# Gates in a 257th column of the scattered rows, bias rows made in block 0, and gathers that add in the DMA

**Trace summary.** The page is one execution under the profiler, slowest core; times in us unless marked ns, Lnnn a source line. Parts: engine busy times, 40 slices in busy tenths (PEclk is TensorE's granted clock), DMA queues, the critical chain, the costliest instruction groups (busy, mean ns, idle before and its releaser), DMA issues.

```text
span 1473.6 us, 17729 instructions
## 1 busy us (share of the span) xinstructions
PE 1266.0 (86%) x4990; PEld 919.5 (62%) x4990; DVE 1251.9 (85%) x1559; ACT 894.3 (61%) x1972; POOL 1174.7 (80%) x626
## 2 busy tenths in 40 slices
PE   3876677989988988989998997999989998989987
PEld 2552222777766857866776766775867676746556
DVE  6589989899979997989889997999889988977853
ACT  4543435676857666676767675776757574645531
POOL 0444868788999889987999889988999799987840
PEclk8567887999999998999999999999999999979989
DMA  5764455787597758975798768886888579466641
GB/s 176 248 225 139 147 180 174 259 247 221 172 341 246 221 153 254 295 257 181 211 308 246 231 183 283 257 274 186 262 275 269 173 208 307 146 201 214 207 129 54
DMA packets 151554, 322.68 MB, mean 219 GB/s; under 512 B 21384, under 2 KB 36112, under 8 KB 146080
## 3 DMA queue, kind: packets, MB, share of 16 engines
q1 hardware_dynamic: 132256, 269.77, 54.8%
q0 software_dynamic: 13056, 41.95, 12.3%
q10 hardware_dynamic: 6144, 9.83, 1.9%
HBM read 256.61 MB, written 39.71 MB: 201 GB/s over the span
## 4 chain that ended last, share of the span: by engine, by line
POOL 33%; issue 28%; PE 15%; DVE 6%; ACT 3%; DMA 0%; POOLq 0%; DVEq 0%; ACTq 0%
POOL hxc L793 16%; POOL dbu L782 11%; PE prod L1074 10%; DVE state L1481 4%; POOL hxc L801 2%; PE prod L1126 2%; PE prod L1269 1%; PE prod L1270 1%; POOL dt L814 1%; POOL dtu L821 1%; POOL slot_x L767 1%; ACT late L1040 1%; DVE hxc L1437 1%; ACT state L869 1%; POOL hxc L808 1%
## 5 line engine op out<-in xcount | busy, mean ns | idle before, releaser
L1481 DVE TENSOR_TENSOR_SCAN state<-state,carry,dbu 128x512 f32<-128x512 f32 x512 | 657.7, 1284 | 92.5 <-ACT state L869 57.3
L782 POOL TENSOR_TENSOR dbu<-dtu,bb 128x1024 f32<-128x1024 f32 x244 | 599.7, 2464 | 50.9 <-DVE state L1481 50.5
L793 POOL TENSOR_TENSOR hxc<-hxc 128x1024 f32<-128x1024 f32 x155 | 374.9, 2419 | 96.9 <-DVE hxc L1437 96.8
L869 ACT ACTIVATE state<-dt,par 128x512 f32<-128x512 f32 x512 | 352.7, 692 | 55.7 <-DVE hxc L1437 40.6
L1437 DVE TENSOR_TENSOR hxc<-state,cb 128x512 f32<-128x512 f32 x512 | 353.8, 691 | 36.8 <-DVE state L1481 1.0
L1074 PE MATMUL prod<-late 128*128 128x256 f32 x1136 | 273.7, 399 | 50.3 <-DMA late<-moe 29.2
L1074 PEld LDWEIGHTS prod<-late 128*128 128x128 f32 x1136 | 230.6, 206 | 89.6 <-issue 60.2
L1074 PE MATMUL prod<-xsT,late 128*128 128x256 f32 (+1 forms) x1280 | 264.8, 362 | 14.5 <-DVE xc L1504 6.6
L1074 PEld LDWEIGHTS prod<-xsT,late 128*128 128x128 f32 x1280 | 224.8, 194 | 56.1 <-issue 20.3
L1126 PE MATMUL prod<-hxc,ident 128*128 128x512 f32 x212 | 120.8, 703 | 34.0 <-DVE hxc L1437 27.8
L867 ACT COPY carry<-state 128x1 f32<-128x1 f32 x384 | 60.8, 158 | 141.9 <-DVE hxc L1437 134.0
(11 more groups left out here) (171 smaller groups left out, 1321.9 us busy)
## 6 DMA issues: line engine op xcount, KB each, us to landing
cb<-bc_rows SPq DMA_DIRECT2D x256, 256.0 KB, 4.5
bb<-bc_rows SPq DMA_DIRECT2D x244, 256.0 KB, 5.3
late<-moe SPq DMA_DIRECT2D x80, 512.0 KB, 5.6
late<-moe SPq DMA_DIRECT2D x40, 1024.0 KB, 6.6
hxc<-hxc POOLq DMA_DIRECT2D x36, 512.0 KB, 7.5
slot_x<-xc SPq DMA_DIRECT2D x18, 512.0 KB, 5.3
xs<-slot_x SPq DMA_DIRECT2D x31, 256.0 KB, 5.8
slot_y<-ys ACTq DMA_DIRECT2D x31, 256.0 KB, 5.4
```

What stands on the lines that cost most here:

```text
L782: nc.gpsimd.tensor_tensor(dbu[:, v % 3, :, :], dtu[:, n % 2, 2 * h:2 * h + 2, :], b, ALU.mult).then_inc(dbu_ready, 1)
L793: nc.gpsimd.tensor_tensor(hxc[:, to, :, :], hxc[:, to, :, :], hxc[:, piece, :, :], ALU.add).then_inc(summed, 1)
L869: nc.scalar.activation(state[:, k % STATES, :], dt[:, (2 * n + h) % 3, k % 2, :], ACT.Exp, scale=par[:, P_ALOG + col(k):P_ALOG + col(k) + ...
L1481: nc.vector.tensor_tensor_scan(state[:, k % STATES, :], state[:, k % STATES, :], dbu[:, v % 3, c, :], carry[:, n % 2, col(k):col(k) + 1], ...
```

**Old kernel.**

| what | before |
|---|---|
| time, median of 3 runs | 1469.25 us (1466.75 to 1470.96) |
| the profiled execution, its own time | 1475.34 us |
| its span | 1473.6 us |
| granted TensorE clock, mean | 0.913 |
| busy: PE, DVE, POOL, ACT | 1266.0, 1251.9, 1174.7, 894.3 us |

**Reference program.**

```python
xn = layernorm(x)                                  # x: 2 x 2048 x 256, 4096 tokens
s  = attn(xn)                                      # Mamba mixer and residual, then SiLU MLP (rmsnorm) and residual
# mixer: in_proj 256 -> 2*512, causal conv of 4 taps, silu, x_proj -> dt, B, C (16 states)
#        h = h * exp(dt*A) + dt*u*B over 2048 time steps;  y = sum over the states of h*C, + u*D, * silu(z); out_proj
# MoE on xn: 8 experts, hidden 1024, top 2
gate_weights = softmax(xn @ gate_w + gate_b)
topk_values, topk_indices = top_k(gate_weights, 2)
expert_out = relu(xn @ w1 + b1) @ w2 + b2          # per expert
ffn = sum over the two of topk_values * expert_out[topk_indices]
out = x + s * silu(ffn)
```

**Change tried.** The rows that are scattered get a 257th column with the gate: POOL writes the first choice's gates into the column, scatters all first choices, writes the second choice's gates (each half once its scatters have landed) and scatters the second choices. ACT multiplies an expert tile's output by that column when it moves it out of PSUM, so `slot_y` holds weighted rows. The bias part (gates times `b2`) of every token is computed on PE at steps 20 to 56 and stored to a new array in HBM, `bias_rows`. In the combination each group's buffer is first loaded from `bias_rows` (`LB`), and then gathers that add in the DMA put the first choice's rows on it and, when those have landed, the second choice's; four buffers instead of two. The diagonal matrices, their matmuls, the gate transposes of that stage and the additions of DVE are gone; ACT reads the buffer and writes its SiLU to PSUM. In the last block the matmuls of Z2 and Z3 stand 9 and 10 steps earlier for PE and 2 earlier for ACT, with DVE at the old steps.

```diff
-D_VECTOR = 5
-D_STEPS = [{"GA": M_TO + 1 + 7 * g, "MX": M_TO + 11 + 7 * g} for g in range(5)] + [
-    {"GA": NK + 2, "MX": NK + 16, "FI": NK + 25}, {"GA": NK + 10, "GT": NK + 18, "MX": NK + 19, "FI": NK + 26},
-    {"GA": NK + 17, "MX": NK + 51, "FI": NK + 59}]
+D_STEPS = [{"GA": M_TO + 1 + 7 * g, "MX": M_TO + 9 + 7 * g, "FI": M_TO + 12 + 7 * g} for g in range(5)] + [
+    {"GA": NK - 2, "MX": NK + 10, "FI": NK + 13}, {"GA": NK + 2, "MX": NK + 39, "FI": NK + 41},
+    {"GA": NK + 6, "MX": NK + 40, "FI": NK + 59}]
+BIAS_AT, BIAS_STEPS = 20, 5
...
-LATER = {"act": {"R": 1, "M": 1, "C": 1, "A": 2, ("MX", 5): 8, ("MX", 6): 5}, "dve": {"B": 2, "M": 1, "C": 1, "A": 0, "Z0": 2, "Z1": 2, "Z2": 2, "Z3": 2}, "pool": {"Y": 1, "A": 1},
+LATER = {"act": {"R": 1, "M": 1, "C": 1, "A": 2, "MX": 2, ("Z2", NB - 1): 8, ("Z3", NB - 1): 9}, "dve": {"B": 2, "M": 1, "C": 1, "A": 0, "Z0": 2, "Z1": 2, "Z2": 2, "Z3": 2, ("Z2", NB - 1): 11, ("Z3", NB - 1): 12}, "pool": {"Y": 1, "A": 1},
...
+    for g in range(NB):
+        at = BIAS_AT + BIAS_STEPS * g
+        out[at].append(("R", "BG", g))
+        out[at + 1] += [("R", "BI0", g), ("R", "BI1", g)]
...
+            if n == NB - 1 and name in ("Z2", "Z3"):
+                at = BASE_STEP + ("Z2", "Z3").index(name) - 2
...
-        out[at["GA"]].append(("D", "GA", g))
+        out[at["GA"] - (2 if g else 0)].append(("D", "LB", g))
         for i in range(2 * NT):
-            out[at["GA"] + (i * 7 // 8 if g < 5 else 0)].append(("D", "G%d" % i, g))
-        out[max(at["GA"], D_STEPS[g - 2].get("FI", D_STEPS[g - 2]["MX"] + 1) + 2) if g >= 2 else at["GA"]].append(("D", "LD", g))
-        out[at.get("GT", at["MX"] - 4)].append(("D", "GT", g))
+            out[at["GA"] + (i // 2 + i // NT * 2 if g < 5 else i // NT * 4)].append(("D", "G%d" % i, g))
+        out[max(at["GA"], D_STEPS[g - 2]["FI"] + 2) if g >= 2 else at["GA"]].append(("D", "LD", g))
         out[at["MX"]] += [("D", "MX0", g), ("D", "MX1", g)]
-        if g >= D_VECTOR:
-            out[at["MX"]] += [("D", "AD0", g), ("D", "AD1", g)]
-        fi = at.get("FI", at["MX"] + 1)
+        fi = at["FI"]
...
+                    sp.dma_start(b2, moe_b2).then_inc(b2_in, 16)
+                elif kind == "R" and name[:2] == "BI":
+                    q = int(name[2])
+                    read_out(sp, key)
+                    sp.dma_start(bias_t[i][:, q * BT:(q + 1) * BT], ys_flat[:, q * BT:(q + 1) * BT]).then_inc(bias_out[q], 16)
...
+                elif kind == "D" and name == "LB":
                     if i == 0:
                         for b in range(2):
                             sp.wait_ge(ys_out[b], 16 * ((TILES + 1 - b) // 2))
-                        sp.dma_start(b2, moe_b2).then_inc(b2_in, 16)
+                            sp.wait_ge(bias_out[b], 16 * NB)
+                    if i >= 4:
+                        full(sp, (kind, "MX1", i - 4))
+                    sp.dma_start(flat3(both[i % 4]), bias_t[i]).then_inc(bias_in[i % 4], 16)
...
-            def scatter(j):
-                for k in range(2):
-                    pool.indirect_dma_start(
-                        out=slot_x, out_offset=bass.IndirectOffsetOnAxis(ap=slots[:, k, j:j + 1], axis=0),
-                        in_=xn_all[:, j, :], in_offset=None).then_inc(scattered, 16)
+            def write_gates(k, half):
+                cols = slice(half * AT // 2, (half + 1) * AT // 2)
+                if k:
+                    pool.wait_ge(scattered[half], 16 * AT // 2)
+                nc.gpsimd.tensor_copy(gate_col[:, cols], gates[:, k, cols]).then_inc(gate_written, 1)
+                pool.wait_ge(gate_written, 2 * k + half + 1)
+
+            def scatter(k, t):
+                pool.indirect_dma_start(
+                    out=slot_x, out_offset=bass.IndirectOffsetOnAxis(ap=slots[:, k, t:t + 1], axis=0),
+                    in_=xn_rows_[:, t, :], in_offset=None).then_inc(scattered[t // (AT // 2)], 16)
...
-                    g, t, k = i, int(name[1:]) // 2, int(name[1:]) % 2
-                    if g == 0 and t == 0 and k == 0:
-                        for b in range(2):
-                            pool.wait_ge(ys_out[b], 16 * ((TILES + 1 - b) // 2))
-                    if g >= 2 and t == 0 and k == 0:
-                        full(pool, (kind, "MX1", g - 2))
-                        if g - 2 >= D_VECTOR:
-                            pool.wait_ge(d_add, 8 * (g - 2 - D_VECTOR) + 8)
+                    g, k, t = i, int(name[1:]) // NT, int(name[1:]) % NT
+                    b, use = g % 4, g // 4
+                    if t == 0 and k == 0:
+                        pool.wait_ge(bias_in[b], 16 * (use + 1))
+                    if t == 0 and k == 1:
+                        pool.wait_ge(gathered[b], 16 * NT * (2 * use + 1))
                     pool.indirect_dma_start(
-                        out=gy[g % 2][:, k, t, :], out_offset=None, in_=slot_y,
-                        in_offset=bass.IndirectOffsetOnAxis(ap=slots[:, k, g * NT + t:g * NT + t + 1], axis=0)
-                    ).then_inc(gathered[g % 2], 16)
+                        out=both[b][:, t, :], out_offset=None, in_=slot_y,
+                        in_offset=bass.IndirectOffsetOnAxis(ap=slots[:, k, g * NT + t:g * NT + t + 1], axis=0),
+                        compute_op=ALU.add).then_inc(gathered[b], 16)
...
-                    for k in range(2):
-                        for t in range(NT):
-                            j = g * NT + t
-                            last = nc.scalar.mul(diag[g % 2][:, k, t, :], ident[:, :], gates[:, k, j:j + 1])
-                    last.then_inc(d_diag, 1)
...
-                    if i >= D_VECTOR:
-                        act.wait_ge(d_add, 8 * (i - D_VECTOR) + 4 * int(name[2]) + 4)
-                    nc.scalar.activation(bank(key), bank(key), ACT.Silu).then_inc(d_gate, 1)
+                    if i:
+                        full(act, (kind, "BI1", i - 1))
+                    nc.scalar.copy(gate_t, bank(key)[0:NE, :]).then_inc(*is_free(key))
+                elif kind == "R" and name[:2] == "BI":
+                    key, q = (kind, name, i), int(name[2])
+                    full(act, key)
+                    if i:
+                        act.wait_ge(bias_out[q], 16 * i)
+                    nc.scalar.copy(ys_flat[:, q * BT:(q + 1) * BT], bank(key)).then_inc(*is_free(key))
+                elif kind == "D" and name[:2] == "MX":
+                    key, q, b = (kind, name, i), int(name[2]), i % 4
+                    act.wait_ge(gathered[b], 16 * 2 * NT * (i // 4 + 1))
+                    free(act, key)
+                    nc.scalar.activation(bank(key), both[b][:, 2 * q:2 * q + 2, :].rearrange("p t d -> p (t d)"),
+                                         ACT.Silu).then_inc(*is_full(key))
...
-                        nc.scalar.copy(rows, bank(key)[:, 0:size(i) * DM]).then_inc(*is_free(key))
+                        for r in range(size(i)):
+                            last = nc.scalar.mul(ys[:, i % 2, r, :], bank(key)[:, r * DM:(r + 1) * DM],
+                                                 slot_gate[:, i % 2, r:r + 1])
+                        last.then_inc(*is_free(key))
...
-                elif kind == "D" and name[:2] == "MX":
-                    b = i % 2
-                    by_diag = i < D_VECTOR
-                    if name == "MX0":
-                        if by_diag:
-                            pe.wait_ge(gathered[b], 16 * 2 * NT * (i // 2 + 1))
-                            pe.wait_ge(d_diag, i + 1)
-                        pe.wait_ge(b2_in, 16)
-                        read_out(pe, (kind, "GT", i))
+                elif kind == "R" and name[:2] == "BI":
+                    key = (kind, name, i)
+                    pe.wait_ge(b2_in, 16)
+                    read_out(pe, (kind, "BG", i))
                     free(pe, key)
                     for r in range(2):
                         t = 2 * int(name[2]) + r
-                        dst = bank(key)[:, r * DM:r * DM + DM]
-                        if by_diag:
-                            for k in range(2):
-                                pe.matmul(dst, diag[b][:, k, t, :], gy[b][:, k, t, :], start=(k == 0), stop=False)
-                        last = pe.matmul(dst, gate_t[:, t * P:t * P + P], b2, start=not by_diag, stop=True)
+                        last = pe.matmul(bank(key)[:, r * DM:r * DM + DM], gate_t[:, t * P:t * P + P], b2, start=True, stop=True)
...
-                elif kind == "D" and name[:2] == "AD":
-                    b, q = i % 2, int(name[2])
-                    key = (kind, "MX%d" % q, i)
-                    at = 8 * (i - D_VECTOR) + 4 * q
-                    full(dve, key)
-                    if q == 0:
-                        dve.wait_ge(gathered[b], 16 * 2 * NT * (i // 2 + 1))
-                    for k in range(2):
-                        for r in range(2):
-                            t = 2 * q + r
-                            dst = bank(key)[:, r * DM:r * DM + DM]
```

(82 more changed lines are left out.)

24 lines of the change are left out of this document (15 added, 9 removed).

**Predicted.** DVE, POOL and PE together were taken to bound the steps until the expert tiles end, then POOL. Terms: 7 + 5 + 6 + 5 - 4 - 1 - 2 = 16 us off 1469.25, so 1453 us, 1438 to 1467 in 8 of 10 cases.

**After the run.** Run time went up by 2.6%.

| what | before | after |
|---|---|---|
| time, median | 1468.0 us (1466.75 to 1470.96, 4 runs) | 1505.82 us (1501.46 to 1511.38, 4 runs) |
| ratio | | 1.0257, 95% interval 1.0216 to 1.0297 |
| the profiled execution, its own time | 1475.34 us | 1507.76 us |
| its span | 1473.6 us | 1506.0 us |

The account below looks back on a forecast made before the run.

Parts of the forecast that it names:

- Before the last scans POOL issues 40 gathers: Combination, before the last scans: 40 gathers at 0.955 us and 0.3 us of issue, 50 us, make POOL the limit.
- The strongest way to the other side: Combination: late adding gathers cost POOL and ACT about 5 us in each of five groups, 25 us; 1478 us; slower 0.09.
- The bias rows cost PE and ACT time in block 0: Block 0, PE busy 61.47 and ACT 33.24 us of 100: the bias rows cost about 1 us.
- About 7 us back in POOL's stretch: Up to the last scan: of some 45 us of PE work removed, only about 7 us come back.
- about 5 us by which the last scans follow closer: End of the combination: the last scans follow POOL closer, a gain of about 5 us.
- minus 4 us for the first bias load: Start of the combination: POOL's first gathers wait for expert rows, then a bias load, a loss of some 4 us.
- Behind the last scan 6 us less: Last scan to output matmuls: with diagonals gone and Z matmuls done ahead, a gain of 6 us.
- 5 us more between rmsnorm and the last MLP matmuls: Between rmsnorm and the last MLP matmuls: bias matmuls and transposes go, a gain of another 5 us.
- ACT's extra small work on the expert tiles: Expert tiles: ACT's extra small work costs 2 us.

**Why the prediction was wrong.**

The kernel went from 1468.0 to 1505.82 us (ratio 1.0257, 1.0216 to 1.0297), where 1453 us was forecast. The main cause is two costs of nearly the same size that the forecast set at nothing and at 1 us. The first is that an indirect gather (a DMA that POOL issues and that fetches rows by a list) that adds in the DMA holds POOL for 1.55 us, where one that copies holds it for 0.95 us, in a stretch that POOL limits; with copying gathers in the changed kernel the time is 1484.42 us, 21.4 us less. The second is the bias work in block 0; without it the time is 1485.72 us, 20.1 us less. Without both it is 1458.19 us, 47.6 us less and 0.6% faster than before (ratio 0.9937, 0.9911 to 0.9962). Each of these three kernels leaves out the additions, the bias or both; they price the two costs.

Point by point:

- Before the last scans POOL issues 40 gathers, priced at 0.955 us each and 0.3 us of issue, 50 us. This step failed. The price was taken from gathers that copy and given to gathers that add. The changed kernel's rows have a median of 1548 ns against 948 ns. Forty of them are 24 us more on the engine that the forecast itself had named as the limit. Put into the kernel before with nothing else, the adding form made the steps 476 to 511 take 120.7 us instead of 106.9, and the kernel 1480.96 us, 12.6 us more (ratio 1.0094, 1.0064 to 1.0125).
- The Trainium skill, "DMA: Bandwidth & Descriptors", section "SWDGE vs HWDGE vs iDMA", says that accumulating in a DMA is to be had from GpSimd alone. The trace agrees so far as it goes: all 64 adding gathers stand on POOL. The Trainium skill, on the same page in the section "Anatomy of one DMA — SWDGE (gpsimd) path", calls the generation of descriptors small and variable, with the fixed cost mostly in the completion. If that generation is what holds POOL, which the trace does not say, it is not small here for the engine that issues: 1.55 of the 4.8 us until the landing, and 0.60 us more than for a copy of the same 128 KB, with 96 more packets each (19200 against 13056 in the queue for 64 gathers). The measurement decides.
- The strongest way to the other side: the adding gathers land late, the waits of POOL and ACT lose 25 us, and the time is 1478 us. The right part of the change was suspected, and the wrong side of it. The landings do come later, 4.8 us after the start of the issue against 3.4, and POOL waits 12.5 us for them in all; but with copying gathers in the changed kernel these waits are 10.7 us, nearly the same, and 21.4 us are back all the same. ACT's waits for gathers do fall with them, from 52.7 us to 24.6, though a landing takes only 0.6 us less, the hold itself: they followed from POOL coming late to the gathers.
- The bias rows cost PE and ACT time in block 0, and that costs about 1 us. This step failed too. It looked at mean busy shares, PE 61.47 and ACT 33.24 us of 100, and took idle time for free time. But steps 0 to 64 lost 20.7 us, and without the bias work all of them came back. PE and ACT work through their lists in order: ACT stood 29.3 us before bias copies until PE had made them, PE stood 10.0 us before bias matmuls until DVE freed a PSUM bank, and the decays, and so the scans, came behind: DVE waited 12.2 us for decays there, and 0.2 us before the change. With the matmuls cut to a fraction, step 64 came 10.3 us earlier, so PE's time is about half. With ACT's copies 2 to 3 steps later in its order the time stayed, 1508.03 us, though the waits for decays fell to 3.0 us: others took their place, such as 21.2 us of POOL for loads that stand in SyncE's order behind the bias stores. How the other half divides among banks, copies and stores stays open.
- About 7 us back in POOL's stretch, about 5 us by which the last scans follow closer, minus 4 us for the first bias load: 8 us. The size held once the gathers copied: the steps 476 to 511 take 100.0 us without both costs, against 106.9 before, 6.9 us less, and the wait for the first bias load was 4.6 us in the changed kernel. The reason given did not hold: the scans were said to wait for the combination's matmuls in PE's order, but in these steps of the kernel before no scan waited at all. What DVE waited for, 7.0 us, was ACT's SiLU behind PE's bias matmuls, ahead of the combination's own products, and that wait went. So the right size is in part luck.
- Behind the last scan 6 us less, and 5 us more between rmsnorm and the last MLP matmuls: 11 us. This was too much. The end takes 78.9 us against 76.6, and even without both costs 72.3 us, 4.3 us less: 3.8 us up to the output matmuls and 0.5 us behind their start. The 6 us were read from a product at 1394.39 us, called the last, and the sum at 1403.66. But it was the last only before PE took over in the chain; DVE's last product started at 1398.34 us and ended at 1399.03, so only 4.6 us lay between it and the sum. Part of the gain stands behind a new wait: the SiLU of group 5 is in ACT's order ahead of block 7's norm, its product in DVE's order ahead of the residual addition, and it waits for its gathers, 12.96 us in the changed kernel and 11.81 us without both costs. And PE's granted clock was lower: PE stood idle for 11.40 us ahead of the 32 output matmuls, and they took 9.46 us at a mean granted clock of 0.75, where before it had stood idle for 1.46 us and they took 7.14 us at 1.00, the 2.4 GHz level. Without both costs it stood idle for 6.51 us, and they took 9.27 us.
- ACT's extra small work on the expert tiles costs 2 us. The runs can neither show nor exclude it: steps 64 to 476 took 1029.5 us in the changed kernel's profiled execution and 1033.3 us before, but 1020.4 us in the kernel that differs from the one before by its adding gathers alone, which come later.

**What to carry to other kernels.**

The price of a DMA form is a price of its own: a gather that adds is measured before it is counted, on the engine that issues it, and not only until it lands. Work that is moved off a full engine onto one that is nearly full in the same stretch is not moved away, so count what the receiving engine has left, here 0.60 us times 40 gathers. And a stretch in which PE is idle for 39% of the time is not free: where engines work in order and share a few PSUM banks, what is put there is weighed by what stands behind it in each order, that of the DMA queue included, and not by the share.

**What the runs showed of the hardware.**

- An indirect gather of 128 rows of 1 KB holds POOL 0.95 us when it copies and 1.55 us when it adds to SBUF (medians of 64: 948 and 1548 ns), and makes 96 packets more when it adds. From the start of the issue to the landing, the kernel before took 3.4 us with the copying form and 4.5 us with the adding one, and the changed kernel 4.2 and 4.8 us.
- In the trace, a POOL instruction behind an adding gather starts some 0.57 us before the gather's end, and ends 2.38 us behind that end, as one behind a copying gather does (2.39 us). So the mean of its records is 0.57 us too long, and the work is not slower.
- In block 0 the 257-element rows cost nothing that shows: a scatter holds POOL for 977 ns with 257 elements and 983 ns with 256 (means of 64), and step 64 is 0.9 us earlier than before when the bias work is out.
